# Which engine does the elementwise passes while a soft-rope attention pipeline fills

## The edit

For the first sequence, VectorE instead of GpSimd adds the two products of queries and keys and makes the remainders and low parts of the splits: six passes. For the second sequence, VectorE instead of GpSimd makes the three parts and the eight weighted cosines; the latter stand in its program in four pairs between the maxima of step 0, while GpSimd had them at step -4. For the third sequence, the load of the input stands at step -6 in SyncE's program, ahead of the first sequence's splits, and not at step -4, behind the transfers that pack them. Sequences 3 to 8 are done as before.

```diff
-THIRD = {"turn x": (0, 0), "values 0": (0, 1), ...
+THIRD = {"load x": (-6, 0), "turn x": (0, 0), "values 0": (0, 1), ...
+WEIGHTED_SECOND = {(-1, 2): (3,), (0, 0): (0,), (0, 1): (1,), (0, 2): (2,)}
...
 # VectorE, from_bank
                             dve.tensor_tensor(turned[n // 2][:, n % 2, :], ps[:, rope_bank(b, 2 + n), :], cw[:, n % 2, :], ALU.mult).then_inc(S["turned"], 1)
+                            if b == 0 and n % 2:
+                                dve.wait_ge(S["turned"], n + 1)
+                                both = turned[n // 2]
+                                dve.tensor_tensor(both[:, 0, :], both[:, 0, :], both[:, 1, :], ALU.add).then_inc(S["qk_sb"], 1)
+                    for t in TWO:
+                        if batch_at(("high q", "high k")[t], r, part) == 0:
+                            dve.wait_ge(S["high_sb"], t + 1)
+                            dve.tensor_tensor(turned[t][:, 1, :], turned[t][:, 0, :], s3[:, 0, t, :], ALU.subtract).then_inc(S["rem_sb"], 1)
+                        if batch_at(("mid q", "mid k")[t], r, part) == 0:
+                            dve.wait_ge(S["mid_sb"], t + 1)
+                            dve.tensor_tensor(s3[:, 2, t, :], turned[t][:, 1, :], s3[:, 1, t, :], ALU.subtract).then_inc(S["split_sb"], 1)
...
 # VectorE, front
+                    if batch_at("parts", r, part) == 1:
+                        dve.wait_ge(S["pn_sb"], 2)
+                        dve.wait_ge(S["U_sb"], FREQS)
+                        for n, (dst, one, two, op) in enumerate(((pos, pos, pn, ALU.subtract), (pos, pT, pos, ALU.mult), (phere, pT, pos, ALU.subtract))):
+                            dve.tensor_tensor(dst[:], one[:], two[:], op).then_inc(S["parts_sb"], 1)
+                            dve.wait_ge(S["parts_sb"], 4 + n)
+                    for f in WEIGHTED_SECOND.get((r, part), ()):
+                        at = FREQS + (f + 1) % FREQS + 1
+                        dve.wait_ge(S["cs_ps"], 1)
+                        dve.wait_ge(S["G_sb"], at)
+                        dve.tensor_tensor(V[:, f, :], G[:, f, :], pos[:], ALU.mult).then_inc(S["V_sb"], 1)
+                        dve.wait_ge(S["V_sb"], at)
+                        dve.tensor_tensor(G[:, f, :], G[:, f, :], phere[:], ALU.mult).then_inc(S["U_sb"], 1)
...
 # GpSimd
-                        if b is not None:
+                        if b is not None and b >= 1:      # "q 1"/"k 1", "high q"/"high k", "mid q"/"mid k"
...
-                    if b is not None:
+                    if b is not None and b != 1:          # "parts", "weighted cosines"
```

More of the change, by code:

```diff
@@ L167 @@
           "turns 2": (-5, 2), "angle 2": (-5, 2), "parts": (-4, 0), "sines": (-4, 0)}
-THIRD = {"turn x": (0, 0), "values 0": (0, 1), "values 1": (0, 2), "node max": (1, 0), "node sums": (1, 1), "turn probs": (3, 1),
+THIRD = {"load x": (-6, 0), "turn x": (0, 0), "values 0": (0, 1), "values 1": (0, 2), "node max": (1, 0), "node sums": (1, 1), "turn probs": (3, 1),
          "keep probs": (3, 2), "positions": (3, 2), "turns 0": (4, 0), "angle 0": (4, 1), "turns 1": (4, 2), "angle 1": (5, 0),
          "turns 2": (5, 1), "angle 2": (5, 2), "parts": (4, 0), "sines": (5, 2), "weighted cosines": (6, 0)}
+WEIGHTED_SECOND = {(-1, 2): (3,), (0, 0): (0,), (0, 1): (1,), (0, 2): (2,)}
 FOLD_AT, CONSTANTS_AT = (-16, 0), (-19, 0)
@@ L847, in _ @@
                         b = batch_at(("high q", "high k")[t], r, part)
-                        if b is not None:
+                        if b is not None and b >= 1:
                             pool.wait_ge(S["high_sb"], 2 * b + t + 1)
@@ L855, in _ @@
                     b = batch_at("parts", r, part)
-                    if b is not None:
+                    if b is not None and b != 1:
                         pool.wait_ge(S["pn_sb"], b + 1)
```

## What the kernel has to compute

```python
logits = (x @ Wr).reshape(B, S, H, K).transpose(0, 2, 1, 3)
node_probs = softmax(logits, axis=-1)
pos = clip(cumsum(node_probs, axis=2) - node_probs, 0.0, MAX_SEQ - 1)
pf = pos.astype(int32); frac = (pos - pf)[..., None]
cos = cos_c[pf] + frac * (cos_c[pf + 1] - cos_c[pf])        # sin alike
cos_w = einsum('bhsk,bhskd->bhsd', node_probs, cos)         # sin_w alike
q_r = q * cos_w + rotate_half(q) * sin_w                    # k_r alike
scores = einsum('bhid,bhjd->bhij', q_r, k_r) * SCALE + log(node_w + 1e-8)
out = softmax(causal(scores)) @ v
```

## The kernel as it stood

| | |
|---|---|
| time, median of 3 runs | 1351.32 us (1350.02 to 1351.82) |
| time of the profiled execution | 1349.46 us |
| span of its profile | 1347.7 us |
| TensorE busy | 1174.9 us, 87% |
| VectorE busy | 914.1 us, 68% |
| ScalarE busy | 679.4 us, 50% |
| GpSimd busy | 599.7 us, 44% |
| mean granted TensorE clock | 0.952 of full speed |
| TensorE busy from 40 to 50, 50 to 60, 60 to 70 us | 0.00, 0.59, 4.01 us of 10 each |
| VectorE busy in the same stretches | 9.62, 9.83, 6.89 us |
| GpSimd busy in the same stretches | 8.42, 9.55, 6.29 us |
| TensorE busy from 150 to 400 us | 233.01 of 250 us |

### Its profile

The page is one execution under the profiler, slowest core; times in us unless marked ns, Lnnn a source line. Parts: engine busy times, 40 slices in busy tenths (PEclk is TensorE's granted clock), DMA queues, the critical chain, the costliest instruction groups (busy, mean ns, idle before and its releaser), DMA issues. The chain is left out here.

```text
span 1347.7 us, 37751 instructions
## 1 busy us (share of the span) xinstructions
PE 1174.9 (87%) x15917; PEld 625.8 (46%) x15917; DVE 914.1 (68%) x1464; ACT 679.4 (50%) x1068; POOL 599.7 (44%) x667
## 2 busy tenths in 40 slices
PE   5267999999999888347799999999999999999985
PEld 3023333333333333123565666656665666656652
DVE  8889797878866663137666776667666776777532
ACT  3325756657564555213354555455644655555442
POOL 5755436373561310316555445544455445544300
PEclk8687999999999999858899999999999999999997
DMA  1522426243451411221112101210122022110200
GB/s 53 121 83 50 105 52 134 51 106 83 78 117 43 113 33 22 88 77 36 46 45 53 40 23 45 53 53 18 38 60 58 14 60 53 53 38 25 53 26 16
DMA packets 61779, 77.97 MB, mean 58 GB/s; under 512 B 9474, under 2 KB 47532, under 8 KB 60588
## 3 DMA queue, kind: packets, MB, share of 16 engines
q1 hardware_dynamic: 56272, 74.28, 22.7%
q10 hardware_dynamic: 5340, 1.28, 0.4%
HBM read 40.44 MB, written 19.92 MB: 45 GB/s over the span
## 5 line engine op out<-in xcount | busy, mean ns | idle before, releaser
L1611 POOL TENSOR_TENSOR b_W<-b_W,b_rot 128x512 f32<-128x512 f32 x128 | 160.5, 1274 | 278.2 <-DVE b_rot L1518 278.2
L589 DVE TENSOR_REDUCE a_mN<-a_ps 128x2 f32<-128x256 f32 (+3 forms) x256 | 202.7, 818 | 56.6 <-PE a_ps L385 56.1
L709 ACT ACTIVATE a_E<-a_ps 128x768 f32<-128x768 f32 (+1 forms) x192 | 168.8, 879 | 134.7 <-PE a_ps L411 132.0
L425 PE MATMUL a_ps<-a_E,a_v 128*36 128x512 f32 (+3 forms) x1024 | 176.9, 445 | 17.2 <-DVE a_Ot L609 9.8
L1219 PE MATMUL b_ps<-b_w_qkv,b_hT 128*128 128x512 f32 x384 | 186.5, 621 | 6.0 <-DMA b_hT<-xs 4.4
L1517 DVE TENSOR_TENSOR b_W<-b_ps,b_tab 128x512 f32<-128x512 f32 x128 | 87.9, 687 | 114.5 <-ACT b_sq L1383 114.5
L1375 ACT ACTIVATE b_E<-b_ps 128x512 f32<-128x512 f32 x128 | 69.4, 595 | 156.5 <-PE b_ps L1187 156.4
L1570 POOL TENSOR_TENSOR b_W<-b_W,b_rn 128x512 f32<-128x512 f32 x128 | 130.1, 1044 | 1.9
L1219 PEld LDWEIGHTS b_ps<-b_w_qkv,b_hT 128*128 128x128 f32 x384 | 69.0, 194 | 79.6 <-issue 64.2
L379 PE MATMUL a_ps<-a_k,a_q 48*64 48x128 bf16 (+3 forms) x1024 | 78.6, 308 | 29.0 <-DMA a_k<-split_rows 19.5
L425 PEld LDWEIGHTS a_ps<-a_E,a_v 128*36 128x36 f32 x1024 | 46.1, 112 | 108.4 <-issue 63.7
(11 more groups left out here) (190 smaller groups left out, 2612.0 us busy)
## 6 DMA issues: line engine op xcount, KB each, us to landing
a_Pq<-kept_probs SPq DMA_DIRECT2D x128, 72.0 KB
b_v_even<-b_v SPq DMA_DIRECT2D x16, 520.0 KB, 5.2
b_v_even<-b_v SPq DMA_DIRECT2D x16, 390.0 KB, 6.2
split_rows<-a_s SPq DMA_DIRECT2D x16, 384.0 KB, 2.6
a_q<-split_rows SPq DMA_DIRECT2D x32, 192.0 KB, 4.1
a_k<-split_rows SPq DMA_DIRECT2D x32, 192.0 KB, 5.3
split_rows<-a_s SPq DMA_DIRECT2D x16, 256.0 KB, 2.1
b_xT<-xs SPq DMA_DIRECT2D x16, 256.0 KB, 2.8
```

The costliest lines, as they stand in the source:

```text
L425: last = pe.matmul(ps[64 * e:64 * e + NODES * AUG, PV, P * j:SEQ], v2[:, j, at:at + NODES * AUG], E[g % 2][:, e, E_OFF[j]:E_OFF[j] + E_COL ...
L589: dve.tensor_reduce(mN[G_ % 2][:, i, 2 * pp:2 * pp + 2], ps[:, first:first + 2, off:off + P * i + P], AX_X, ALU.max).then_inc(S["max_sb"], 1)
L709: act.activation(E[g % 2][:, :, CHUNK_OFF[c]:CHUNK_OFF[c] + n], ps[:, S0:S0 + 2, 0:n], ACT.Exp, scale=SCALE_A).then_inc(S["E_sb"], 1)
L1611: pool.tensor_tensor(w, w, r, ALU.add).then_inc(S["add_sb"], 1)
```

## Forecast, written ahead of the run

VectorE, slowed by GpSimd, was taken to bound the fill; 11.7 us of moved passes against faster other passes put pair 1's maximum at 67.9 instead of 72.41 us. A middle gain of 4.8 us gave 1346.5 us, range 1344.3 to 1349.4.

## Measured

Change in run time: -0.58%.

| | before | after |
|---|---|---|
| time, median of four executions each | 1350.67 us (1348.20 to 1351.82) | 1341.38 us (1339.93 to 1343.79) |
| ratio, 95% interval | | 0.9942 (0.9925 to 0.9959) |
| time of the profiled execution | 1349.46 us | 1343.79 us |
| span of its profile | 1347.7 us | 1342.0 us |
| VectorE busy | 914.1 us | 912.4 us |

The kernel became faster by 0.58%, 7.8 us by the ratio. The two traces differ by 5.7 us. VectorE got 17 more passes and was yet busy for 1.7 us less.

A forecast was written before the change was run, and what follows sets the result against it.

The forecast's parts named there:

- VectorE is slowed by GpSimd and sets the pace of the fill: In the fill, VectorE works gapless from 40.2 us to pair 0's maxima; a two-operand pass takes 1.63 us beside GpSimd, 0.69 alone.
- The moved passes cost 0.69 us each, 11.7 us in all, and VectorE's other passes fall to 0.43 and 0.69 us: On VectorE in the fill, 17 moved passes add 11.7 us; position, turn and angle passes speed up, the scan stays near 1.2.
- The sum: VectorE's fill passes added up with GpSimd still: pair 1's first maximum begins at about 67.9 us instead of 72.41, 4.5 sooner.
- the last one, maxima mixed with weighted passes: End of VectorE's fill: four maxima steps mixed with eight weighted passes, from 59.0 to about 67.9 us, 8.9 us forecast.
- The terms ahead of it: VectorE's earlier fill: products and splits end at 47.1 us, scan and positions 49.8, turns and angles 56.8, parts 59.0.
- The first scores come 3 us sooner and do not bind: TensorE's first scores in the fill move from 59.4 to about 56.4 us, as the last split does, and no longer bind.
- The third input's load must lie ready: In the fill, the third input, for which TensorE waited 5.75 us at 65.9 us, lies ready before.
- Behind the fill everything shifts as a whole: After the fill the program is the same and should shift as a whole, by 4 to 5.5 us, 4.8 in the middle.
- The strongest rival, moved passes of 1.4 us even with GpSimd still: On VectorE, two float operands slow moved passes: 12 us more, about 1358 us; no own chance, slower by over 0.2% 0.06.
- A gain of 4.8 us from a start of 1351.3, so 1346.5 us, and no less than 1344.3: Whole kernel: the fill's middle gain of 4.8 us gives 1346.5 us, range 1344.3 to 1349.4; faster by over 0.2% 0.76.

## Looking back

### Why the mechanism was right and the size too small

The main cause is that GpSimd no longer works beside VectorE while VectorE makes the second sequence's angles. Its twelve turn and angle passes took 17.1 us beside GpSimd (47.88 to 65.02 us) and 6.9 us alone (49.47 to 56.41 us). With 16 passes that nobody waits for put on GpSimd from 41 to 63 us, and the rest of its program as it was, the changed kernel took 1355.1 us where it had taken 1344.3, and VectorE's passes went from 0.43 and 0.69 us back to 1.1 to 1.5 us. With only the second sequence's parts and weighted cosines moved (and the early load), the kernel took 1344.5 us against 1349.4 before, which is the whole gain within the scatter. The early load has to be there as well: with it put back late, 2.6 of the 5.4 us that the fill had gained in the traces were left.

By point:

- **VectorE is slowed by GpSimd and sets the pace of the fill.** Right. The Trainium skill says the same under "SBUF — State Buffer", section "Who interferes with whom": a VectorE instruction with two inputs in on-chip memory contends with a GpSimd instruction that reads it, and so does one in a two-port mode, while one with at most one such input and outside these modes does not. The trace agrees: beside the GpSimd passes that were added a two-input pass took 1.52 us, and the product of a PSUM bank (where TensorE writes) with a tile kept its 0.64 us (two in 1.28 us); the one-input passes, 0.43 us alone, took 1.14 us, as the page has it for the two-port mode alone. For the two-port mode the page also has the one that comes later blocked for the whole of the other's instruction. The traced durations do not add up to that. The 16 added GpSimd passes would take at least 16.6 us (the shortest, beside products from PSUM, took 1.04) and the fifteen VectorE passes beside them take 9.4 us alone, together 26.0 us, but both were through in 21.8 us (41.25 to 63.06). By the starts, the two engines took turns: VectorE's one-input passes began 1.18 us apart (55.48, 56.66 us) and GpSimd began a pass about as often, where 0.43 and 1.04 us one after the other make 1.47. So the engines do wait for each other, but the measured pair costs less than the two durations; whether the wait covers only a part of each instruction is not shown.
- **The moved passes cost 0.69 us each, 11.7 us in all, and VectorE's other passes fall to 0.43 and 0.69 us.** Right; the trace after shows these durations, but for three turns at 0.48 and 0.49 us. The sum put the first maximum of pair 1 at 67.9 us; it began at 66.83. The term that was most too large is the last one, maxima mixed with weighted passes: 8.9 us forecast, 8.25 measured. Passes in a row follow each other by 0.61 to 0.73 us, and the start of one often lies ahead of the end shown for the last. The terms ahead of it gave the other 0.4 us, most of it in the splits.
- **The first scores come 3 us sooner and do not bind.** Right, though by 2.5 us. With the splits alone moved (and the early load) they came as early and the kernel took 1350.8 us against 1349.4; with the splits alone left on GpSimd they came 3.0 us later than in the changed kernel, and the kernel took 1344.5 us. So six of the seventeen moved passes give nothing that the runs can show.
- **The third input's load must lie ready.** Right, and worth more than its single clause told. With the load late again the gain by the ratio was 2.6 us, where eight executions of the changed kernel gave 4.6 (the two intervals overlap), and VectorE waited 2.15 us for scores behind the input. With the load alone early nothing changed (1349.3 us against 1349.6), since the input's copy on ScalarE stands behind sines that wait for VectorE's angles. The load and the quiet GpSimd each remove one of two waits on the same step; the load pays only once the other is gone.
- **Behind the fill everything shifts as a whole.** Right in the traces: 5.5 us at 92 us, 5.1 at 522 us, 5.7 in the span. That the last agrees so well is in part luck, as the last 785 us of a trace, which the change does not touch, alone differ by up to 4 us.
- **The strongest rival, moved passes of 1.4 us even with GpSimd still.** It did not occur: they took 0.68 and 0.69 us.
- **A gain of 4.8 us from a start of 1351.3, so 1346.5 us, and no less than 1344.3.** This step failed: the start of the sum, and the width of the range. 1341.38 us was measured, 5.1 below the forecast. 0.7 us is the shift (5.5 in the trace for 4.8). 1.6 us is the start: the forecast counted from a median of three executions, 1351.3 us, while 48 executions have a mean of 1349.7. The other 2.8 us are put down to the draw of four executions, which is inferred and not shown: eight more of the same kernel had a median of 1344.3 us, ratio 0.9966 (0.9952 to 0.9981). A range of 2.2 us below the forecast was no wider than the scatter of single executions, and took the base as exact.

A large part of that scatter arises in code that the change does not touch, from the last of the attention's eight outputs to the final norm's last pass. These are the lines of both, first of the kernel before, then of the run with only the second sequence's passes moved (ns of the shortest, median and longest, then the start of the first and the last in us):

```profile
L835 POOL TENSOR_TENSOR a_x1T<-a_yc,a_rs x8: 1262/1265/1273, 185.7 to 558.3; 128x512 f32<-128x512 f32 x8
L1554 DVE TENSOR_SCALAR b_y<-b_y,b_mv,b_rf x32: 337/343/348, 1093.0 to 1343.9; 128x128 f32<-128x128 f32 x32
```

```profile
L850 POOL TENSOR_TENSOR a_x1T<-a_yc,a_rs x8: 1260/1266/1272, 180.3 to 552.6; 128x512 f32<-128x512 f32 x8
L1569 DVE TENSOR_SCALAR b_y<-b_y,b_mv,b_rf x32: 337/341/348, 1085.1 to 1334.1; 128x128 f32<-128x128 f32 x32
```

The same work took 785.6 us in one and 781.5 in the other, 4 us apart, and in six more traces 783.1 to 785.8. What makes it differ from execution to execution was not tested.

### What to carry to other kernels

When VectorE's passes over on-chip tiles show two or three times their lone duration, add GpSimd's work to the same account: moving it onto VectorE can shorten VectorE's own way, here 11 passes more before the first maximum and yet 5.1 us sooner. Ask of each moved piece whether VectorE has urgent work beside it; six of the seventeen passes here did not need to move. Look for the second wait that ends on the same step before counting an early load as worth nothing or everything, and take the range of a 0.4% effect from the scatter of executions as well.

### What the runs showed of the hardware

The slowing is not a fixed factor. Beside GpSimd a one-input pass that takes 0.43 us alone mostly took 1.1 to 1.4 us, a two-input pass 1.3 to 1.6 us instead of 0.69, and the scan 2.05 us instead of 1.22, each about as long as the GpSimd pass beside it (1.1 to 1.8 us). The slowing goes both ways: in the kernel before the scan began first, at 42.61 us, and took 1.31 us, and it was GpSimd's pass beside it, from 42.80 us, that took 2.18 us where the one ahead of it took 1.27.

One stretch took some 3 us longer in two traces without any change of the program there. From the first to the third copy of turned maxima the kernel before took 66.4 us (92.46 to 158.90) and the changed one 66.7, but the changed kernel with the third input's load put back late took 69.3 (89.86 to 159.16), and the one with 16 passes added on GpSimd 69.2. Half of it goes with the granted TensorE clock. From the second to the third copy the clock was 1.00 (2.4 GHz throughout) and TensorE busy for 26.62 of 28.12 us in the kernel before (130.78 to 158.90); with the load late it was 0.96, so for a part of the time 1.2 GHz, and TensorE busy for 28.08 of 29.58 us (129.58 to 159.16). The windows of the late load and of the changed kernel's second trace (busy us and instructions of TensorE, its weight loads, VectorE, ScalarE and GpSimd, then granted clock, DMA share, GB/s) show it inside that stretch, with TensorE full in both:

```profile
130.00:140.00 10.00, 10.00 (x120) 3.58 (x116) 7.72 (x13) 4.78 (x7) 0.00 (x0) 0.89 0.02 4
```

```profile
130.00:140.00 10.00, 10.00 (x110) 3.40 (x107) 9.05 (x15) 7.35 (x10) 0.00 (x0) 1.00 0.14 28
```

From the first to the second copy the mean clock explains nothing: 39.72 us at 0.71 with the load late, 38.32 us at 0.69 before; the cause of that half stays open. So the trace with the load late kept nothing of its 2.6 us at 160 us, though its twelve executions did in the median. A single trace can hide or invent a gain of this size.
